# A gate tangent in two parts, moved into the last steps of a projection

**Profiler page.** One profiled execution on the slowest core, in us unless ns is written; L12 is line 12 of the kernel. 1 busy time (PEld: TensorE's weight loads), 2 busy tenths in 40 slices (PEclk: granted clock), 3 DMA queues, 4 the chain that ended last, 5 costly groups with the idle time before them and its releaser, 6 DMA issues. The chain is left out here.

```text
span 1174.9 us, 16556 instructions
## 1 busy us (share of the span) xinstructions
PE 1058.0 (90%) x5276; PEld 828.7 (71%) x5276; DVE 716.1 (61%) x1651; ACT 535.6 (46%) x1396; POOL 502.4 (43%) x582
## 2 busy tenths in 40 slices
PE   8789999999699996898999996968998998989995
PEld 3468888888555553576777774756887887877784
DVE  2687585845487874566777646846258267284534
ACT  3235555566366665222222332564465464554324
POOL 1445343432300100355777672749268177184000
PEclk9999999999799999999999998989999999999998
DMA  7000000000300000467431201000000002000001
GB/s 247 1 1 1 2 1 1 1 1 2 101 2 1 1 1 13 108 194 211 106 101 54 72 19 72 1 0 1 1 1 1 1 1 108 2 3 1 1 1 37
DMA packets 37453, 43.22 MB, mean 37 GB/s; under 512 B 20372, under 2 KB 31573, under 8 KB 36727
## 3 DMA queue, kind: packets, MB, share of 16 engines
q1 hardware_dynamic: 37368, 42.16, 12.2%
HBM read 40.98 MB, written 1.18 MB: 36 GB/s over the span
## 5 line engine op out<-in xcount | busy, mean ns | idle before, releaser
L703 POOL TENSOR_SCALAR L_prob<-L_prob,L_rinv 128x128 f32<-128x128 f32 (+1 forms) x256 | 108.7, 437 | 185.1 <-DVE L_rinv L604 184.1
L462 ACT ACTIVATE L_prob<-bank,L_nmx 128x128 f32<-128x128 f32 (+1 forms) x256 | 104.8, 419 | 33.3 <-DVE L_nmx L600 33.1
L278 PE MATMUL bank<-w_hi,L_xh 128*128 128x512 f32 x192 | 90.8, 473 | 20.3 <-DVE L_xl L527 12.9
L1079 ACT ACTIVATE M_silu<-bank 128x512 f32<-128x512 f32 x52 | 31.1, 598 | 162.1 <-PE bank L1050 162.1
L1098 POOL TENSOR_TENSOR M_silu_w<-M_silu,M_spread 128x512 f32<-128x512 f32 x48 | 65.2, 1359 | 70.5 <-issue 29.4
L698 POOL TENSOR_TENSOR L_q_rot<-L_t_cos,L_t_sin 128x512 f32<-128x512 f32 x40 | 51.1, 1278 | 97.8 <-DVEq L576 97.8
L931 DVE TENSOR_REDUCE X_mx<-bank 128x2 f32<-128x512 f32 x128 | 80.3, 683 | 19.5 <-PE bank L861 19.5
L502 ACT ACTIVATE L_probT<-bank 128x384 f32<-128x384 f32 x128 | 62.4, 487 | 53.7 <-PE bank L340 51.5
L912 ACT ACTIVATE X_probT<-bank 128x512 f32<-128x512 f32 x128 | 68.2, 606 | 37.3 <-PE bank L870 37.1
L350 PE MATMUL bank<-L_probT,L_V 128*128 128x256 f32 x256 | 78.2, 388 | 2.6 <-DVE L_outT L656 2.6
L278 PE MATMUL bank<-w_lo,L_xh 128*128 128x512 f32 x192 | 79.0, 412 | 0.0
(11 more groups left out here) (305 smaller groups left out, 2891.8 us busy)
## 6 DMA issues: line engine op xcount, KB each, us to landing
M_spread<-comb_rows SPq DMA_DIRECT2D x16, 384.0 KB, 3.7
wA<-in_L_attn_w_qkv SPq DMA_DIRECT2D x4, 1280.0 KB, 12.6
M_spread<-comb_rows SPq DMA_DIRECT2D x16, 256.0 KB, 5.2
raw_g<-in_L_ffn_wg SPq DMA_DIRECT2D x16, 192.0 KB, 3.3
raw_u<-in_L_ffn_wu SPq DMA_DIRECT2D x16, 192.0 KB, 3.8
raw_d<-in_L_ffn_wd SPq DMA_DIRECT2D x8, 384.0 KB, 5.1
ffn_raw<-in_L_ffn_W SPq DMA_DIRECT2D x3, 1024.0 KB, 7.8
wA<-in_L_attn_Wq SPq DMA_DIRECT2D x4, 512.0 KB, 8.0
```

Source lines behind the costliest of these rows:

```text
L278: m = pe.matmul(b_proj[u % 2][:, :], x[:, kc, i * P:(i + 1) * P], ww, start=(kc == 0 and z == 0), stop=(kc == KC - 1 and z == 2))
L462: m = act.activation(prob[:, n % NPROB, c0:c1], b_score[n % 2][:, c0:c1], ACT.Exp, bias=nmx[:, n % 4, i:i + 1], scale=-1.0, accum_out=rsum ...
L703: m = pool.tensor_scalar(prob[:, n % NPROB, c0:c1], prob[:, n % NPROB, c0:c1], rinv[:, n % 4, i:i + 1], 1.0, ALU.mult, ALU.mult)
```

**Old kernel.**

| what | us |
|---|---|
| time, median of 3 runs | 1173.2 (1171.68 to 1174.57) |
| the profiled execution's own time | 1176.73 |
| its span | 1174.9 |
| TensorE matmuls busy | 1058.0 (90%) |
| VectorE busy | 716.1 (61%) |
| ScalarE busy | 535.6 (46%) |
| GpSimd busy | 502.4 (43%) |

**Reference program.**

```python
qkv = x @ w_qkv.T
qg, k, v = jnp.split(qkv, [2 * H * D, 2 * H * D + KV * D], axis=-1)
q, gate = jnp.split(qg, 2, axis=-1)
...
q = _rope(_layernorm(q, q_norm_w, q_norm_b), cos, sin)     # k likewise
attn = jax.nn.softmax(jnp.where(causal, scores, -jnp.inf), axis=-1)
out = jnp.einsum('bhqk,bhkd->bhqd', attn, v)
out = out.transpose(0, 2, 1, 3).reshape(B, S, H * D)
out = out * jax.nn.sigmoid(gate)
return out @ w_o.T
```

**Modification.** On ScalarE's stream the one tangent after the 15 steps becomes two of half the size, one in step 10 and one in step 11. The table that holds the tangent is loaded in step 10, behind the last logarithm and exponential of this batch, and the other table is loaded again in step 12. The copies of the turned q tiles in steps 11 and 12 now stand behind the tangents and not ahead of them. The other engines' streams are as before.

```diff
                     if gated and k in (3, 5):
                         ln_moe.rstd(act, (k - 3) // 2)
-                if gated:
-                    act.preload_act_table_set("exp_and_others")
-                    m = HQ // 2
-                    first = gateT[:, 0:m, :, :].rearrange("p m s t -> p (m s t)")
-                    act.activation(first, first, ACT.Tanh, scale=0.5).then_inc(gate_ready, m)
-                    act.preload_act_table_set("natural_log_exp_and_others")
+                    if gated and k == NQ:
+                        act.preload_act_table_set("exp_and_others")
+                    if gated and k in (NQ, NQ + 1):
+                        m = HQ // 4
+                        first = gateT[:, m * (k - NQ):m * (k - NQ + 1), :, :].rearrange("p m s t -> p (m s t)")
+                        act.activation(first, first, ACT.Tanh, scale=0.5).then_inc(gate_ready, m)
+                    if gated and k == NQ + 2:
+                        act.preload_act_table_set("natural_log_exp_and_others")
```

**Outcome.** Change in run time: -0.38%.

The changed kernel took 1170.07 us (median of 22 runs, 1165.45 to 1174.37) beside 1174.22 us for the kernel before (22 runs, 1171.68 to 1179.43). The ratio is 0.9962, with a 95% interval of 0.9950 to 0.9973: about 4.5 us less (3.2 to 5.9 by the interval). The medians themselves differ by 4.15 us.

What follows compares the result with a forecast made beforehand. Where the change acts, ScalarE alone was taken to set the time. A chain gain of 3.0 us, plus 4 chances in 10 of another 1.3 us from full clock, gave 3.5 us on average: 1169.6 us, range 1167.3 to 1172.0.

Steps and rivals of the forecast that it cites:

- The chain, forecast 3.0 us: ScalarE from its copy at 761.48 to the second batch's high half: start near 769.7 instead of 772.65, 3.0 us gained.
- A half tangent: On ScalarE, each of the two tangents: estimated at 1.9 us, half of 3.62 and a little fixed cost.
- The last turn of q comes some 0.7 us later and fits under the second tangent: On TensorE: the turn waits some 0.7 us longer for its bank, hidden under ScalarE's second tangent.
- Full clock at the projection: Second batch's first projection on TensorE: about 1.7 us instead of 2.97, another 1.3 us gained; 4 chances in 10.
- The idle waits: TensorE under the new chain: idle about 2.6 us before the last turn and 2 us before the projection.
- The fall that was feared: TensorE's clock may fall after the new idles, since an idle of 2.38 us came just before a fall elsewhere.
- The sum that was given, 3.5 us on average: Whole gain: 3.0 us of chain, with 4 chances in 10 of another 1.3 us from full clock.
- the warning: Against full clock at the projection: TensorE still idles about 2.6 and 2 us; 2.38 us preceded a fall elsewhere.
- Nothing is given back later: After the second batch's first projection: all that follows hangs on it, so it moves as a whole.
- The time: Whole kernel: 1169.6 us, range 1167.3 to 1172.0; faster by over 0.3% 0.50, within 0.3% 0.46, slower 0.04.
- Slower by a clock that falls earlier and stays low: TensorE's clock low through the scores and first two projections: near 1176.5 us; chance of slower 0.04.
- The price: Low clock through scores and first two projections: some 30 passes at 0.2 us more each, with the gain of 3.0.

**Why the prediction was right, and what of it was short.**

The main cause of the measured gain (ratio 0.9962, about 4.5 us) is a shorter chain of ScalarE ahead of its first write of the second batch's x, the high half; in the profiled executions it gives 3.27 us, and the clock of TensorE behind it another 1.27. Of the two table loads (1.28 us each) and the tangent (3.62 us) that stood behind the last copy of q, with the other engines soon idle, the first load and the tangent, in two parts, now run largely while ScalarE would have waited for TensorE and GpSimd. From ScalarE's copy of a turned q tile in step 10, just ahead of the change, to the high half it is 7.91 us and not 11.18. With TensorE kept busy by extra matmuls in the kernel before, ScalarE's order unchanged, the trace gained only 1.07 us and the times at most 3.1 (ratio 0.9992, interval 0.9974 to 1.0011), so the clock alone isn't the cause. With the first load alone moved into step 10 and the clock still at 0.50 at the projection, the trace gained 1.39 us by the chain alone. The times by themselves can't part the two shares: their interval, 3.2 to 5.9 us, holds 3.27 and 4.53. That the clock gives its 1.27 us in other executions than the profiled one is not shown.

- **The chain, forecast 3.0 us, measured 3.27.** A half tangent, estimated at 1.9 us, took 1.91 and 1.90. The sum took the instructions one behind the other. In the trace a tangent and a copy that follow each other overlap: the copy at 762.33 starts before the tangent of 760.51 has ended at 762.42. The three such places make 0.29 us. The Trainium skill (ScalarE: Activation LUTs, What ACT_TABLE_LOAD costs) says that back-to-back activations overlap by about 93 ns; the trace agrees, with 0.09, 0.10 and 0.10 us.
- **The last turn of q comes some 0.7 us later and fits under the second tangent.** It did: it started 4.45 us behind the step-10 copy, 0.80 later than before, and was over at 763.77, while the tangent ran to 764.71. With the tangent in one part it did not fit: TensorE waited 4.36 us, the turns came onto the chain, and the trace gained, from the step-10 copy to GpSimd's first work on the second batch, 1.55 us and not 4.53.
- **Full clock at the projection, 4 chances in 10, worth 1.3 us.** The size was right: 1.70 us at full clock against 2.97 at 0.50, so 1.27. The chance is the weak step, as far as the profiled execution goes. The idle waits were forecast at about 2.6 and 2 us and came to 2.66 and 1.52. The fall that was feared did come, behind the wait of 2.66 us, but early: the clock was back before the projection, and what ran slowly in between held nothing up. With the clock of the changed kernel held up by extra matmuls the stretch from the step-10 copy to GpSimd's first work was the same 13.14 us. The sum that was given, 3.5 us on average, was thus too small by about 1.0 beside that stretch: some 0.27 of chain, the rest clock. The lines that were cited beside the warning, with the idle of 2.38 us in the kernel before, don't hold the fall itself; the timeline behind them does, where the passes take 0.63 us from 730.99 on and about 0.4 ahead of it.
- **Nothing is given back later.** From GpSimd's first work to the end five executions of kernels that are alike there, that of before and the four variants that were run, took 394.1 to 395.8 us and the changed one 391.96, so no loss is seen. The ratio of the times (4.5 us, 3.2 to 5.9) agrees with the stretch (4.53).
- **The time.** 1169.6 us was forecast and 1170.07 measured, inside the range. The nearness owes something to the kernel before, which took 1174.22 us over more runs and not 1173.2: the gain forecast was 3.6 us (its own terms, 3.5 off 1173.2, give 1169.7). By the measured ratio 1173.2 us would have become 1168.7, still inside the range.
- **Slower by a clock that falls earlier and stays low.** Its first half happened: the clock was low from about 763.5 to 766.9 us, through the scores. It did not stay low through the projections, and nothing was lost. The price, 30 passes at 0.2 us each less the gain of 3.0, comes to 1176.2 us from 1173.2, not the 1176.5 given.

**What to carry to other kernels.**

Where an engine does work at a border that only later stages need (here tables and tangents for gates that are first read 20 us later), look for waits of the same engine ahead of the border and cut the work to their size. The cut matters as much as the place: one part of 3.62 us kept TensorE waiting 4.36 us for the copy behind it, and ScalarE then waited for the turn; the first of two parts of 1.9 kept it waiting too, 2.66 us, but the turn that came of it was over before the second part ended. Read a gain of a few microseconds from the stretch between two events around the change, not from two spans.

**What the runs showed of the hardware.**

- **Two executions differ by several microseconds where nothing was changed.** The step-10 copy, ahead of any change to ScalarE's order, came between 758.60 and 763.03 us in the six traces (the kernel before, the changed one and four variants), and the time from GpSimd's first work on the second batch to the end varied by 3.8 us. One source is the clock. In the trace of before an idle of 2.31 us is followed by a fall, in that of after the same idle is not; the same turns take 1.07 and 0.66 us (granted clock 0.56 from 823 to 824 us, and 1.00 from 815 to 816). First TensorE's timeline of the kernel before, then of the changed one:

```profile
823.02 1.07 PE L289 MATMUL bank<-ident,L_q_rot 128*128 128x128 f32 x4 [2.31 <-POOL L_q_rot L696]
```

```profile
815.67 0.66 PE L289 MATMUL bank<-ident,L_q_rot 128*128 128x128 f32 x4 [2.31 <-POOL L_q_rot L698]
```

  Ahead of the last turn of q it was so at 1.88 us: with extra matmuls behind that turn in the kernel before, the clock fell during it and it took 0.80 us; with the first load alone moved, the clock stayed at 1.00 and it took 0.66. So idles of these lengths can't be counted as a fall or as none.

- **A table load off the chain gave 1.43 us, little more than its own 1.28.** The Trainium skill (ScalarE: Activation LUTs, What ACT_TABLE_LOAD costs) puts a switch at about 2.66 us, 1.28 of load and 1.38 of drain. In the changed kernel the load begins 0.02 us behind the copy ahead of it (759.20 to 759.22) and the tangent 0.01 behind the load (760.50 to 760.51), and with the first load alone moved into step 10, off the chain, ScalarE's chain from the last copy of q to the high half was 1.43 us shorter. The measurement decides: no such drain is seen in this kernel.
